# Two-layer graph and expert kernel: small inputs packed and moved back, Wd spread over blocks, products on the high half first, router tail and statistics placed differently

**Trace summary.** One profiled execution on the slowest core, in us unless ns is written; L12 is line 12 of the kernel. 1 busy time (PEld: TensorE's weight loads), 2 busy tenths in 40 slices (PEclk: granted clock), 3 DMA queues, 4 the chain that ended last, 5 costly groups with the idle time before them and its releaser, 6 DMA issues.

```text
span 1000.4 us, 14385 instructions
## 1 busy us (share of the span) xinstructions
PE 960.1 (96%) x4548; PEld 739.3 (74%) x4548; DVE 772.6 (77%) x1380; ACT 672.4 (67%) x846; POOL 279.0 (28%) x269
## 2 busy tenths in 40 slices
PE   7998999999999999999999999999999999998996
PEld 2446777777777777777777777776778777777996
DVE  5748788888888888979797979798968888465443
ACT  1237877777777777787878787876776777543442
POOL 7951012111212121212030302121122312056555
PEclk9999999999999999999999999999999999999999
DMA  9999989999989998999999999999997999344520
GB/s 349 363 353 378 358 310 366 317 368 314 365 315 359 327 352 315 371 317 349 337 346 346 338 348 332 357 328 315 323 358 267 324 323 374 113 122 146 149 64 27
DMA packets 97452, 304.68 MB, mean 305 GB/s; under 512 B 13410, under 2 KB 23906, under 8 KB 97378
## 3 DMA queue, kind: packets, MB, share of 16 engines
q1 hardware_dynamic: 89712, 287.54, 80.4%
q0 software_dynamic: 6224, 15.94, 4.2%
q10 hardware_dynamic: 1442, 0.28, 0.1%
HBM read 289.65 MB, written 14.52 MB: 304 GB/s over the span
## 4 chain that ended last, share of the span: by engine, by line
PE 63%; DVE 24%; ACT 4%; issue 4%; DMA 3%; ACTq 1%; DVEq 0%; SPq 0%; POOL 0%; POOLq 0%
PE agg L822 39%; DVE a_lo L593 15%; PE hb L857 9%; PE yb L936 5%; PE agg L837 5%; ACT a_hi L502 3%; DMA raw<-in_adj 2%; PE hb L892 2%; ACT rec L552 2%; DVE rec L742 1%; DVE st L731 1%; PE tb L870 1%; PE tb L847 1%; DVE rec L727 1%; DMA rows_i<-in_rowid 1%
## 5 line engine op out<-in xcount | busy, mean ns | idle before, releaser
L593 DVE TENSOR_TENSOR a_lo<-raw,a_hi 128x1024 fp32r<-128x1024 f32 x480 | 573.2, 1220 | 120.9 <-ACT a_hi L502 115.2
L502 ACT ACTIVATE a_hi<-raw 128x1024 fp32r<-128x1024 f32 x480 | 503.4, 1060 | 154.3 <-PE agg L822 81.4
L822 PE MATMUL agg<-a_hi,xw_hi 128*128 128x512 f32 x960 | 391.2, 407 | 17.8 <-DVE a_lo L593 15.8
L822 PE MATMUL agg<-a_hi,xw_lo 128*128 128x512 f32 x960 | 377.6, 393 | 0.0
L822 PE MATMUL agg<-a_lo,xw_hi 128*128 128x512 f32 x960 | 374.9, 390 | 0.0
L822 PEld LDWEIGHTS agg<-a_hi,xw_hi 128*128 128x128 f32 x960 | 180.5, 188 | 89.3 <-DVE a_lo L593 53.2
L822 PEld LDWEIGHTS agg<-a_hi,xw_lo 128*128 128x128 f32 x960 | 180.3, 188 | 41.4
L822 PEld LDWEIGHTS agg<-a_lo,xw_hi 128*128 128x128 f32 x960 | 180.7, 188 | 34.0
L476 POOL DMA_INDIRECT records<-rec,pos_b x64 | 101.7, 1590 | 229.2 <-DVE pos_b L782 214.6
L462 POOL TENSOR_TENSOR veps<-mv,eps 128x4 f32<-128x4 f32 x16 | 16.4, 1026 | 425.6 <-DVE mv L736 425.6
L585 ACT ACTIVATE eh<-hb,b1c 128x512 f32<-128x512 f32 x72 | 48.5, 686 | 58.0 <-PE hb L857 35.3
(11 more groups left out here) (140 smaller groups left out, 708.1 us busy)
## 6 DMA issues: line engine op xcount, KB each, us to landing
raw<-in_adj SPq DMA_DIRECT2D x512, 512.0 KB, 5.4
raw<-records SPq DMA_DIRECT2D x43, 132.0 KB, 2.1
xb<-in_x SPq DMA_DIRECT2D x22, 256.0 KB, 5.5
recs<-records SPq DMA_DIRECT2D x28, 132.0 KB, 2.3
recs<-in_x SPq DMA_DIRECT2D x10, 256.0 KB, 6.1
wd<-in_Wd POOLq DMA_DIRECT2D x4, 512.0 KB, 12.3
records<-zrec SPq DMA_DIRECT2D x8, 132.0 KB, 1.7
records<-rec,pos_b POOLq DMA_INDIRECT x64
```

The source lines that it names most:

```text
L502: nc.scalar.activation(a_hi[:, t % RING], raw[:, t % RAW], ACT.Copy).then_inc(adj_hi, 1)
L593: nc.vector.tensor_tensor(a_lo[:, t % RING], raw[:, t % RAW], a_hi[:, t % RING].bitcast(F32), ALU.subtract).then_inc(adj_lo, 1)
L822: mm = nc.tensor.matmul(agg[B % 2][:], wt[:, j, :], a[:, t % RING, q, :], start=(j == 0 and n == 0), stop=(j == TILES - 1 and n == 2))
```

**Timings so far.**

| what | value |
|---|---|
| time, median of 3 runs (lowest to highest) | 1002.18 us (1001.98 to 1005.54) |
| profiled execution: time / span | 1002.21 us / 1000.4 us |
| PE busy (TensorE matmul) | 960.1 us (96%) |
| DVE busy (VectorE) | 772.6 us (77%) |
| ACT busy (ScalarE) | 672.4 us (67%) |
| POOL busy (GpSimd) | 279.0 us (28%) |
| moved by DMA | 304.68 MB, mean 305 GB/s |
| granted TensorE clock, mean | 0.995 |

**Computes.**

```python
xn  = layernorm(x)
agg = relu((adj @ xn) @ W_agg)
s   = sigmoid(w)[:, None]
x   = x + s * agg + (1 - s) * xn

xf  = layernorm(x)
H   = gelu(xf @ W1 + b1)
probs  = softmax(H @ Wg + bg)
assign = argmax(probs)
for e in range(8):
    y = H @ Wd[e] + bd[e]
    out += where(assign == e, probs[:, e:e+1] * y, 0)
x   = x + out
```

**Modification.** The eleven small inputs are concatenated on the host to one array and loaded by one transfer, issued by ScalarE at unit 4 of the first block and not before it; the sigmoid of `w` is taken at unit 14. `lower` is asked for at unit 6 in place of the start, `W1` at unit 8 in place of 2. The four parts of `Wd` and then `bd` are issued 16 ticks apart from tick 128 on, and not after the first block. The router bias is added by ScalarE as the copy's bias. The products of a tick are ordered so that the four on `a_hi` come first, behind a wait on ScalarE alone, and the two on `a_lo` behind a second wait. The second normalisation of a block is done half on GpSimd, its statistics over two ticks, the tile table over twice as many ticks. The late part of the router stands 16 ticks back in place of 10, and the first three groups of expert tiles start at other ticks.

```diff
--- before.py
+++ after.py
@@ -69,7 +69,8 @@
 ACT_G = (23, 24, 28, 29, 32)
 ACT_TANH = 36
 DVE_X1 = 6
-DVE_AGGR = 7
+DVE_ST = 7
+DVE_AGGR = 8
 DVE_XN = 10
 DVE_XL = 18
 DVE_S1 = 34
@@ -78,10 +79,11 @@
 DVE_POS = 41
 DVE_TAB = 42
 POOL_IDX = 12
+POOL_WD = 4 * CHUNKS
 POOL_PUT = 42
 SP_X = -12
 SP_ZERO = 45
-LATE = 10
+LATE = 16
 
 EX_T = 0
 EX_XH = 3
@@ -91,7 +93,7 @@
 EX_Y = (17, 18, 21, 22)
 EX_S = (20, 21, 24, 25)
 EX_OUT = (22, 23, 26, 27)
-START = [436, 498, 506, 516, 531, 539, 547, 555, 563,
+START = [453, 485, 508, 516, 531, 539, 547, 555, 563,
          571, 579, 587, 595, 603, 611, 619, 627, 635]
 
 TAIL_G = min(g for g in range(NG) if START[g] >= TICKS)
@@ -99,6 +101,10 @@
         TICKS + (g - TAIL_G) * GT if g < FIRST_G[PARTS - 1] else
         TICKS + SP_ZERO + E + (g - FIRST_G[PARTS - 1]) * GT for g in range(NG)]
...
+SMALL = (("s", TILES), ("wagg", C), ("idn", P), ("wg", HC * QUAD), ("b1c", HC), ("bgc", 1), ("rnk", E),
+         ("starts", E), ("run", E), ("tvec", ETM), ("rows", TILES + 1))
 
...
@@ -228,6 +224,18 @@
         wt = sb("wt", [1, E])
 
         recs0 = sb("recs0", [P, 2, GT, REC])
+
+
+        small = {}
+        o = 0
+        for name, width in SMALL:
+            small[name] = packed[:, o:o + width]
+            o += width
+        s, wagg, idn = small["s"], small["wagg"], small["idn"]
+        wg = small["wg"].rearrange("p (h e) -> p h e", h=HC)
+        b1c, bgc, rnk = small["b1c"], small["bgc"], small["rnk"]
+        starts_sb, run, tvec = small["starts"], small["run"], small["tvec"][0:1]
+        rows_i = small["rows"].bitcast(I32)
 
         w1_raw = eh[:, 0, 0, :]
         low_f = eh[:, 1, 0, 0:P]
@@ -257,9 +265,6 @@
         lb = bank("lb")
         hb = [bank("hb0"), bank("hb1")]
         yb = [bank("yb0"), bank("yb1")]
-
-        smalls = [(s, w), (wagg, W_agg), (idn, ident), (wg, Wg), (b1c, b1), (bgb, bg),
-                  (rnk, rank), (starts_sb, starts), (run, starts), (tvec, tiles), (rows_i, rowid)]
 
         small_in = sem("small_in")
@@ -420,7 +426,6 @@
             nc.gpsimd.memset(cum[:], 0.0).then_inc(consts_done, 1)
             nc.gpsimd.memset(taken[:], 0.0).then_inc(consts_done, 1)
             pool.wait_ge(consts_done, 7)
-            nc.gpsimd.dma_start(low_f, lower).then_inc(low_in, 16)
 
             for n in range(UNITS):
 
@@ -441,27 +446,36 @@
                     nc.gpsimd.tensor_scalar(xn_f[n % XNB][:, k * C:(k + 1) * C], x_set[n % XB][:, k, :],
                                             mv1[:, i, 0:1], rs1[:, i:i + 1], ALU.subtract, ALU.mult
                                             ).then_inc(su_xn_pool, 1)
-                if n == 2:
+                if n == 6:
+                    nc.gpsimd.dma_start(low_f, lower).then_inc(low_in, 16)
+                if n == 8:
                     nc.gpsimd.dma_start(w1_raw, W1).then_inc(w_in, 16)
 
-            pool.wait_ge(small_in, 16 * len(smalls))
+            pool.wait_ge(small_in, 16)
             pool.wait_ge(low_in, 16)
             nc.gpsimd.tensor_copy(low_ones[:], low_f).then_inc(low_done, 1)
             nc.gpsimd.tensor_copy(zrec[:, 2 * C + 1:2 * C + 2].bitcast(I32), rows_i[:, TILES:TILES + 1]
                                   ).then_inc(low_done, 1)
-            nc.gpsimd.dma_start(bdb[:], bd).then_inc(wd_in, 16)
-            for h in range(HC):
-                nc.gpsimd.dma_start(wd[:, h], Wd[h]).then_inc(wd_in, 16)
             pool.wait_ge(low_done, 2)
             nc.gpsimd.dma_start(table[ZERO_ROW:ZERO_ROW + P, :], zrec[:]).then_inc(zero_in, 16)
 
             for t in range(CHUNKS, END):
+
+                for h in range(HC):
+                    if t == POOL_WD + h * CHUNKS // 2:
+                        nc.gpsimd.dma_start(wd[:, h], Wd[h]).then_inc(wd_in, 16)
+                if t == POOL_WD + HC * CHUNKS // 2:
+                    nc.gpsimd.dma_start(bdb[:], bd).then_inc(wd_in, 16)
                 b = block_at(t, DVE_AGGR)
                 if b is not None:
                     pool.wait_ge(mv_done, (b + 1) * TPB)
                     nc.gpsimd.tensor_tensor(veps[:], mv[:, :, 1], eps[:], ALU.add).then_inc(veps_done, 1)
                     pool.wait_ge(veps_done, b + 1)
                     nc.gpsimd.tensor_tensor(rstd[:], veps[:], expo[:], ALU.pow).then_inc(rstd_done, 1)
+                    pool.wait_ge(rstd_done, b + 1)
+                    for k in range(2, TPB):
+                        nc.gpsimd.tensor_scalar(rec[:, b % 2, k, C:2 * C], rec[:, b % 2, k, 0:C], mv[:, k, 0:1],
+                                                rstd[:, k:k + 1], ALU.subtract, ALU.mult).then_inc(xn_pool_done, 1)
                 b = block_at(t, POOL_IDX)
                 if b is not None:
                     if b >= 2:
@@ -488,12 +502,6 @@
 
         @block.scalar
         def _(act):
-            for dst, src in smalls:
-                to = dst[:].bitcast(F32) if dst is rows_i else dst[:]
-                nc.scalar.dma_start(to, src).then_inc(small_in, 16)
-            act.wait_ge(small_in, 16 * len(smalls))
-            nc.scalar.activation(s[:], s[:], ACT.Sigmoid).then_inc(s_done, 1)
-
             def split(t):
 
                 act.wait_ge(raw_in[t % RAW], 16 * (t // RAW + 1))
@@ -506,8 +514,14 @@
                 act.wait_ge(su_xn_pool, (n + 1) * 2)
                 nc.scalar.activation(xw_hi[:, n * TPB:(n + 1) * TPB, :], xn_f[n % XNB], ACT.Copy).then_inc(su_hi, 1)
                 if n == 4:
+                    nc.scalar.dma_start(packed[:], smalls).then_inc(small_in, 16)
+                if n == 11:
                     act.wait_ge(w_in, 16)
                     nc.scalar.activation(w1_hi[:], w1_raw, ACT.Copy).then_inc(w_hi, 1)
+                if n == UNITS - 2:
+                    act.wait_ge(small_in, 16)
+                    nc.scalar.activation(s, s, ACT.Sigmoid).then_inc(s_done, 1)
+
             def skip(b, k):
                 if k == 0:
                     act.wait_ge(xs_in, 16 * (b + 1))
@@ -568,7 +582,7 @@
                 if b is not None:
                     n = HID_N[(0, b, HC)]
                     act.wait_ge(hid_mm, n + 1)
-                    nc.scalar.copy(part, hb[n % 2][:]).then_inc(hid_act, 1)
+                    nc.scalar.activation(part, hb[n % 2][:], ACT.Identity, bias=bgc).then_inc(hid_act, 1)
                 b = late_at(t, ACT_TANH)
                 if b is not None:
                     act.wait_ge(z_done, b + 1)
@@ -602,8 +616,8 @@
                         dve.wait_ge(su_st, n * TPB + k + 1)
                         nc.vector.bn_aggr(mv1[:, n * TPB + k, :], st[:, n % 2, k, :]).then_inc(su_mv, 1)
 
-                if n != 1 and n <= UNITS:
-                    v = max(n - 1, 0)
+                if n != 2 and n <= UNITS:
+                    v = n if n < 2 else n - 1
                     dve.wait_ge(su_rstd, v + 1)
                     if v >= XNB:
                         dve.wait_ge(adj_mm, (v - XNB + 1) * CPU)
@@ -622,7 +636,7 @@
                                             xn_f[v % XNB].rearrange("p (a b) -> p a b", b=C),
                                             xw_hi[:, v * TPB:(v + 1) * TPB, :].bitcast(F32),
                                             ALU.subtract).then_inc(su_lo, 1)
-                if n == 8:
+                if n == 13:
                     dve.wait_ge(w_hi, 1)
                     nc.vector.tensor_tensor(w1_lo[:], w1_raw, w1_hi[:].bitcast(F32), ALU.subtract).then_inc(w_lo, 1)
                 if n == UNITS:
@@ -726,19 +740,20 @@
                     dve.wait_ge(skip_done, (b + 1) * TPB)
                     nc.vector.tensor_tensor(rec[:, b % 2, :, 0:C], rec[:, b % 2, :, 0:C], xb[:, 0], ALU.add
                                             ).then_inc(x1_done, 1)
-                    dve.wait_ge(x1_done, b + 1)
-                    for k in range(TPB):
+                for k in range(TPB):
+                    b = block_at(t, DVE_ST + k // 2)
+                    if b is not None:
+                        dve.wait_ge(x1_done, b + 1)
                         nc.vector.bn_stats(st[:, 0, k, :], rec[:, b % 2, k, 0:C]).then_inc(st_done, 1)
                 b = block_at(t, DVE_AGGR)
                 if b is not None:
                     dve.wait_ge(st_done, (b + 1) * TPB)
                     for k in range(TPB):
                         nc.vector.bn_aggr(mv[:, k, :], st[:, 0, k, :]).then_inc(mv_done, 1)
-                for k in range(TPB):
-                    b = block_at(t, DVE_XN + k // 2)
+                for k in range(2):
+                    b = block_at(t, DVE_XN + k)
                     if b is not None:
-                        if k == 0:
-                            dve.wait_ge(rstd_done, b + 1)
+                        dve.wait_ge(rstd_done, b + 1)
                         nc.vector.tensor_scalar(rec[:, b % 2, k, C:2 * C], rec[:, b % 2, k, 0:C], mv[:, k, 0:1],
                                                 rstd[:, k:k + 1], ALU.subtract, ALU.mult).then_inc(xn_done, 1)
                 b = block_at(t, DVE_XL)
@@ -749,7 +764,6 @@
```

(61 more changed lines are left out.)

**Effect.** New time over old: 0.9737, so faster.

The changed kernel takes 977.21 us (median of four runs, 975.60 to 977.97) against 1002.08 us, so the medians lie 24.9 us apart. The ratio of the runs is 0.9737, with an interval of 0.9720 to 0.9754, which is 26.4 us of 1002.08. The spans of the two profiled runs lie 26.6 us apart; the changed kernel's is that of its fastest run. The forecast was 988 us with 979 to 997.

A forecast was written before the change was run, and what follows sets the result against it. The prediction took TensorE to bound the block loop, with only its gaps to win: 3 us at the start, 3 us net for Wd and bd, 8 us for low-half waits, 14 us off 1002, so 988 us, range 979 to 997.

The forecast's parts named there:

- What can be won are TensorE's gaps.: Whole kernel: TensorE sets the block loop's time, so only its idle gaps, of three kinds, can be won, 14 us together.
- The block loop, forecast 8 us from 10.8 us of waits for the low half: Between 120 and 830 us: reordered products and spread router work make most of 29 low-half waits vanish, about 8 us.
- The start, forecast 3 us: First block: one packed transfer, asked for later, removes ScalarE's wait for the eleventh small input, about 3 us.
- Wd, forecast 4 us won and 1 given back: 60 to 100 us: moving Wd and bd to later blocks with DMA slack wins about 4 us, gives 1 back.
- The tail keeps its work: End of the kernel: its work stays as it was, so no gain was counted there.
- The way to be slower: Late GpSimd normalisations and starved later blocks lose 0.6 us in each of 16 blocks, about 1012 us; chance of slower 0.04.

**Why the direction was right and the size too small.**

The main cause of the measured 25 us (24.9 by the medians, 26.6 between the spans of the two profiled runs) is the time that TensorE lost behind VectorE's low halves in the block loop; it was forecast as such, but too small. With nothing changed but the order, four products on the high half first, the kernel went from 1002.6 to 992.7 us; with the old order put back, the changed kernel took 986.5 in place of 977.2 us. So the order is worth 9 to 10 us, both with the rest of the change and without it. Spreading VectorE's work takes 3 us out of one block, the one with the six steps of the first tile table (54.7 us before, 53.7 with the order alone, 51.6 with all but the order, 50.9 with both). In the regular blocks it also took away one of two waits, but the products of every kernel that has it follow one another more slowly, and the two cancel.

By stretches of the two traces: the first two blocks gave 10.1 us where the forecast had 6 (3 for the start, 4 less 1 for Wd), the block loop 13 to 14 where it had 8, and what is left at the end about 2.8 where it had nothing.

Point by point:

- **"What can be won are TensorE's gaps."** Right: its idle time fell by 23.6 of the span's 26.6 us.
- **The block loop, forecast 8 us from 10.8 us of waits for the low half.** This is the step that failed most, by its size. The traces show 13 to 14 us: 7.6 in blocks 2 to 11, 3.8 in block 12, and about 2.3 of what the last blocks won (an estimate: 0.77 us each for three blocks, as in the others). The view of waits lists idle time between modelled ends. At a wait of 0.35 us the starts of the products show 0.63 us lost: 0.17 us of overlap that the last product before the wait doesn't get, and 0.11 us at the restart, beside the 0.35. And the view left out part of the idle time. The window of the kernel before from 120 to 840 us has 720.00 less 704.35, so 15.6 us, and the forecast took the smaller row and then discounted it:

```profile
120.00:840.00 720.00, 704.35 (x3255) 549.58 (x3248) 612.86 (x921) 543.62 (x659) 139.41 (x99) 1.00 0.93 335
```

- **What the forecast left out, against it.** Adj products that wait for nothing start 0.2294 us apart before the change and 0.2342 us apart after it. Over 192 products that is 0.9 us a block, some 13 us in fourteen blocks (an estimate from these distances). So the waits taken away were worth about 1.6 us in each regular block, and the 0.8 us that a block won is what the slower products left of it. In the forecast the products kept their distance. The Trainium skill, "Trainium Kernel Development and Optimization", section Performance Expectations, says that matmul busy time is a poor measure of how near a kernel is to its limit, since matmuls are pipelined, and that weight loads are a good one. Here both shares rose, that of weight loads from 74 to 77% and that of matmuls from 96 to 98%, while the time fell by 2.5%; neither showed by itself how much was to be won.
- **The start, forecast 3 us.** Right. With the eleven transfers kept and only the wait for them moved, the kernel was about 3 us faster. Block 0 ended 5.4 us earlier, and block 1, which shares the DMA engines with Wd, took 2.6 us of it back: the full DMA engines that the forecast counted on.
- **Wd, forecast 4 us won and 1 given back.** The mechanism was right; the size was right by the times and too small by the traces. With Wd and bd early again the changed kernel took 3.2 us longer by the medians, but block 1 took 57.6 us in place of 51.2 to 52.9, so 4.6 to 6.3 us, near the 6.9 us that the bytes take at 381 GB/s. Where the bytes now land, in blocks 4 to 6, the blocks take 50.9 us like all others: nothing was given back. TensorE stood still for 5.1 us between 60 and 100 us before the change; the forecast read that idle time as the price, as it did with the waits. The Trainium skill, "Trainium Kernel Development and Optimization", section Key Constraints, says that DMAs asked for by different engines run on the same 16 DMA engines and interleave. The trace agrees: Wd goes through GpSimd's queue and adj through SyncE's, and with Wd early TensorE waited for adj's halves in block 1.
- **"The tail keeps its work", and so no term for the end of the kernel.** From the end of block 12 on 5.1 us were won, some 2.8 of them beyond what the low halves explain. A group of experts 13 ticks earlier did move 32 products with Wd out of the tail, but moved work costs TensorE about as much in the blocks. What was won are waits again: in blocks 13 to 15 TensorE's idle time fell from 5.7 us to under 0.2 us, among them 1.5 us for ScalarE and 1.4 us for a group's records; from there on it is 13.1 us before and 14.2 us after. With the three groups put back to their old ticks the changed kernel took 981.9 us, 4.7 us more, and its trace shows one wait of 1.9 us for a group's records with a granted clock of 0.79 for the 8 us around and behind it, together about 3.6 us.
- **The way to be slower** (GpSimd's normalisations late for the transposes, moved transfers starving the blocks) didn't come about: in the changed kernel TensorE has no idle time at all between 120 and 840 us.

Left open: why the products follow one another more slowly, 0.233 to 0.234 us apart in all kernels with the packed inputs and the spread work and 0.229 to 0.230 us in the three without (the kernel before, that with the order alone, and that with the wait for the small inputs moved). It isn't the 32 bytes by which the tiles had moved: with these undone the distance was 0.233 us. It isn't GpSimd working at the same moment: in the changed kernel the distance is 0.234 us whether GpSimd works or not. It isn't the order of the products, as the kernels with either order have either distance. Which other part of the change is behind it was not tried. It matters: blocks of 50.8 us with the order alone, a wait of 0.24 us among them, against 50.9 us without any wait say that the slower products cost what the last wait gave.

**What to carry to other kernels.**

Where products of several kinds share a chunk, take first those whose operand is ready first, and put the wait for the later operand as late as the sums allow: here that, with the spread work, turned two waits per block into none. Price a wait of TensorE by the distance between the starts of the products around it and not by the idle time that a view lists, and compare the distance between products that don't wait before and after: it can take back unseen what the waits gave. Moving work out of the tail wins nothing if TensorE is as busy where it goes; look for the wait that goes with it. A transfer that nobody needs soon cost most of its full time here where the DMA engines were full and the buffers had just been emptied, and nothing a few blocks later.

**What the runs showed of the hardware.**

- Between 18 and 22 us of the kernel before the granted TensorE clock was 0.57, so mostly at the lower of its two levels (1.2 GHz in place of 2.4), behind 3.8 us without a product. With the order alone TensorE stood still for 3.5 us at the same place, and the clock stayed at 1.00: block 0 ended at 66.7 and not at 69.8 us, against 64.5 us without the wait. So the one idle stretch costs 2 or 5 us of block 0; that the clock makes the whole difference was not shown.
- The length of an idle stretch alone did not tell whether the clock would fall. Behind 1.9 us without a product at 817 us the granted clock was 0.79 over 8 us, and behind 2.2 us at 730 us, with the order alone, it was 0.77 and 0.81 in two windows of 4 us; behind 2.5 us at 830 us of that same kernel and 1.4 us at 840 us of the kernel before it stayed at 1.00.
- A product that waits costs more than its idle time: starts 0.75 and 0.34 us apart around an idle time of 0.35 us, where 0.23 us is the rule.
- The same products at a granted clock of 1.00 followed one another 0.2294 us apart in one kernel and 0.2342 us apart in another, all through the block loop.
- Moving 2.6 MB of loads to a stretch whose DMA share was 0.94, and 0.97 with them, cost nothing that a trace shows.
